# Step sizes made during the lookups, the last piece quantised later, square sums moved, scans in odd slots

**Trace summary.** How to read it: one execution, slowest core, us unless ns; L and a number is a source line. 1 busy time by engine, 2 the same in 40 slices (tenths; PEclk the granted TensorE clock), 3 DMA queues, 4 the chain that set the end, 5 groups by cost and what they waited for, 6 DMA issues and landing times.

```text
span 1858.8 us, 31486 instructions
## 1 busy us (share of the span) xinstructions
PE 1759.0 (95%) x11072; PEld 1380.7 (74%) x11072; DVE 1382.0 (74%) x1756; ACT 1096.2 (59%) x1611; POOL 587.3 (32%) x420
## 2 busy tenths in 40 slices
PE   6896789999999999999999999999999999889998
PEld 3445667777787777777777777777778787668887
DVE  6896587877777777777777777777877777648774
ACT  6864456666667666666576766666666667542111
POOL 0001233343334343434344434343343434300000
PEclk9997899999999999999999999999999999999999
DMA  7313233333324242433334334333332334321000
GB/s 177 84 24 121 79 97 103 91 102 91 102 91 110 85 134 81 122 91 101 103 93 147 114 85 129 89 105 102 91 102 91 102 91 116 98 86 42 11 11 17
DMA packets 100239, 172.45 MB, mean 93 GB/s; under 512 B 15152, under 2 KB 48176, under 8 KB 99936
## 3 DMA queue, kind: packets, MB, share of 16 engines
q1 hardware_dynamic: 99616, 169.73, 31.6%
q0 software_dynamic: 576, 2.10, 0.3%
HBM read 152.37 MB, written 2.62 MB: 83 GB/s over the span
## 4 chain that ended last, share of the span: by engine, by line
PE 77%; DVE 11%; issue 5%; ACT 3%; POOL 2%; DMA 1%; SPq 0%; DVEq 0%; POOLq 0%; ACTq 0%
PE ps_O L509 8%; PE ps_O L510 8%; PE ps_O L511 8%; PE ps_Y L620 7%; PE ps_X L509 7%; PE ps_X L511 6%; PE ps_X L510 6%; PE ps_G L511 6%; PE ps_G L509 6%; PE ps_G L510 5%; PE ps_T L605 2%; DVE acc L1309 2%; DVE gl L1112 2%; DVE fall L1331 1%; DVE mk L1151 1%
## 5 line engine op out<-in xcount | busy, mean ns | idle before, releaser
L461 POOL TENSOR_TENSOR wl_<-wraw,wh 128x512 fp32r<-128x512 f32 x256 | 370.7, 1469 | 406.4 <-ACT wh L839 406.4
L473 POOL TENSOR_TENSOR gacc<-gacc,gsq 128x512 f32<-128x512 f32 x112 | 172.6, 1541 | 538.2 <-ACT gsq L1019 538.2
L1266 DVE SCALAR_TENSOR_TENSOR xc<-ps_X,wo,xc 128x496 f32<-128x496 f32 (+2 forms) x384 | 275.4, 717 | 63.6 <-ACT xc L970 54.1
L509 PE MATMUL ps_X<-xh,wh 128*128 128x512 f32 x512 | 217.0, 424 | 12.6 <-DVE xc L1266 12.6
L509 PE MATMUL ps_O<-woh,gh 128*128 128x512 f32 x512 | 204.2, 399 | 25.9 <-DVE gl L1112 15.9
L1016 ACT ACTIVATE gh<-gg 128x512 fp32r<-128x512 f32 x128 | 80.6, 630 | 228.6 <-DVE gg L1286 228.6
L509 PE MATMUL ps_G<-xh,wh 128*128 128x512 f32 x512 | 210.6, 411 | 0.0
L511 PE MATMUL ps_X<-xh,wl_ 128*128 128x512 f32 x512 | 204.1, 399 | 0.0
L510 PE MATMUL ps_X<-xl,wh 128*128 128x512 f32 x512 | 203.4, 397 | 0.0
L510 PE MATMUL ps_O<-wol,gh 128*128 128x512 f32 x512 | 201.1, 393 | 0.0
L511 PE MATMUL ps_G<-xh,wl_ 128*128 128x512 f32 x512 | 200.8, 392 | 0.0
(11 more groups left out here) (303 smaller groups left out, 3633.3 us busy)
## 6 DMA issues: line engine op xcount, KB each, us to landing
wraw<-in_w_raw SPq DMA_DIRECT2D x130, 512.0 KB, 3.6
wo<-in_w_out SPq DMA_DIRECT2D x130, 259.5 KB, 3.7
da_rows<-row_store SPq DMA_DIRECT2D x256, 64.0 KB, 3.2
bd<-sco SPq DMA_DIRECT2D x256, 64.0 KB, 2.0
wbc<-in_w_bc SPq DMA_DIRECT2D x17, 517.0 KB, 6.0
xr<-in_x_cols SPq DMA_DIRECT2D x32, 256.0 KB, 6.2
stage<-in_w SPq DMA_DIRECT2D x4, 896.0 KB, 5.0
stage<-in_w2t SPq DMA_DIRECT2D x4, 896.0 KB, 5.3
```

The lines of the kernel that those rows point to most:

```text
L461: nc.gpsimd.tensor_tensor(wl_[:, b1, cols], wraw[:, b1, cols], wh[:, b1, cols].bitcast(F32), ALU.subtract).then_inc(wl_done, 1)
L473: nc.gpsimd.tensor_tensor(gacc[:, :], gacc[:, :], src, ALU.add).then_inc(gacc_done, 1)
L509: pe.matmul(dst, sh, mh, start=(start and i == 0), stop=False)
L1266: ins = nc.vector.scalar_tensor_tensor(out=d[:, :, k:], in0=src[:, :, :L - k], scalar=w[:, CK - 1 - k:CK - k], in1=d[:, :, k:], op0=ALU.mu ...
```

**Old kernel.**

| what | value |
|---|---|
| time, median of 3 | 1861.62 us (1860.42 to 1861.7) |
| profiled execution, its time | 1860.69 us |
| its span | 1858.8 us |
| PE busy | 1759.0 us, 95% |
| DVE busy | 1382.0 us, 74% |
| ACT busy | 1096.2 us, 59% |
| POOL busy | 587.3 us, 32% |
| TensorE's granted clock, 140 to 200 us | 0.72 |
| the same, 290 to 380 us | 1.00 |

**Task.**

```python
xq = quantise(x)            # |x| against 32 sorted thresholds -> step d, zero point z
                            # (clip(round(x / d) + z, 0, 31) - z) * d
proj = xq @ in_proj_w.T     # gate 8192, x 8192, B 8*128, C 8*128, dt 128
xBC  = silu(conv4(xBC) + conv_b)
dt   = softplus(dt + dt_bias); dA = dt * -exp(A_log)
# per chunk of 32 tokens = one sequence, 128 heads of 64, 8 groups:
scores = (C @ B.T) * exp(cum_i - cum_j) * tril * dt_j
y = scores @ xh + D * xh    # (the state between chunks is kept in the reference)
g = y * silu(gate)
g = g * rsqrt(mean over the group(g*g) + eps) * norm_w
x = x + g @ out_w.T
x = x + ffn(lora_linear(x)) # the stages behind it are not touched by the change
```

**Modification.**

- TensorE makes the first half's dt projection in the middle of the last lookup, and VectorE and ScalarE make the first half's step sizes from it behind the lookups; its turn and its store to DRAM come in slot 0 instead of slot 1.
- The last piece is quantised in slot 1 of the first group, behind its other VectorE work, and its low part follows in slot 2. The loads of acc (2 MB) and wl (1 MB), which use the same memory, are issued in slot 3.
- The second half's dt projection goes from slot 3 to 4, its VectorE work is gathered in slot 5, its turn goes from slot 6 to 7.
- The scan of a pair of slots goes from its even slot into the odd slot before; at a group's first slot it goes ahead of the y work. The load of its rows is issued in the odd slot too.
- The sums of squares go ahead of the output products in slot 1, into another PSUM bank, and what reads them goes ahead of slot 1's y work.
- The tile dts gets memory of its own among the mixer's tiles.

```diff
 woh, wol = mx("woh", [P, 2, HID], F32R), mx("wol", [P, 2, HID], F32R)
-dts = mx("dts", [P, 2, HT, H])
...
 r4 = mx("r4", [P, HT])
+dts = mx("dts", [P, 2, HT, H])
...
     plain(PIECES - 1)
-    sp.wait_ge(xl_done, PIECES)
-    sp.dma_start(acc[:, :, :], x_rows).then_inc(acc_in, 16)
-    sp.dma_start(wl[:, :, :], w2).then_inc(lin_in, 16)
...
             n = g * SLOTS + s
-            if s % 2 == 0 and not (is_at(g, 0) and s == 0):
-                if is_at(g, GROUPS) and s == 0:
+            if s == 0 and not is_at(g, 0):
+                if is_at(g, GROUPS):
                     sp.wait_ge(dat_out, 32)
-                load_rows(s // 2)
+                load_rows(0)
...
                 sp.dma_start(wbc[:, :], w_bc[d + 1]).then_inc(wbc_in, 16)
-            if is_at(g, 0) and s == 1:
+            if is_at(g, 0) and s == 0:
...
                 load_rows(0)
-                spread_scores(0)
+            if is_at(g, 0) and s == 3:
+                sp.wait_ge(xl_done, PIECES)
+                sp.dma_start(acc[:, :, :], x_rows).then_inc(acc_in, 16)
+                sp.dma_start(wl[:, :, :], w2).then_inc(lin_in, 16)
+            if s % 2 and s < SLOTS - 1:
+                load_rows((s + 1) // 2)
...
                 store_rows(1)
-            if s % 2 == 0 and not (is_at(g, 0) and s == 0):
+            if s % 2 == 0:
...
                 continue
+            if s == 1 and not is_at(g, 0):
+                root(g)
...
                 nc.gpsimd.tensor_tensor(gacc[:, :], gacc[:, :], src, ALU.add).then_inc(gacc_done, 1)
-            if s == 1 and not is_at(g, 0):
-                root(g)
...
-    def lookup(i, b):
+    def lookup(i, b, midway=None):
...
         for g in range(LG):
+            if midway and g == LG // 2:
+                midway()
...
         lookup(i, i)
-    with pe.Fori(1, PIECES // 2) as i:
+    with pe.Fori(1, PIECES // 2 - 1) as i:
...
+    def first_steps():
+        pe.wait_ge(xl_done, K)
+        pe.wait_ge(dz_done, PIECES - 1)
+        dt_projection(0)
...
+    lookup(PIECES - 2, 0)
+    lookup(PIECES - 1, 1, midway=first_steps)
...
         new_half = first or is_at(g, GROUPS)
-        if first:
-            pe.wait_ge(xl_done, K)
-            pe.wait_ge(dz_done, PIECES - 1)
-        if is_at(g, GROUPS):
-            pe.wait_ge(xl_done, PIECES)
...
                     pe.wait_ge(gate_done, n)
+                pe.wait_ge(wl_done, 2 * n + 1)
+                project(pG, wh[:, b0, HID:2 * HID], wl_[:, b0, HID:2 * HID], half).then_inc(g_proj, 1)
...
+            def turn_x():
+                pe.wait_ge(xs_done, n)
...
                     wait(pe, var_read, g)
-                pe.wait_ge(wl_done, 2 * n + 1)
-                project(pG, wh[:, b0, HID:2 * HID], wl_[:, b0, HID:2 * HID], half).then_inc(g_proj, 1)
...
-            def turn_x():
-                pe.wait_ge(xs_done, n)
                 if first and s == 1:
-                    pe.wait_ge(dtz_done, 1)
-                if first and s == 2:
                     pe.wait_ge(dat_done, 1)
-                if first and s == 4:
+                if first and s == 5:
                     pe.wait_ge(dtz_done, 3)
-                if first and s == SLOTS - 1:
+                if s == 0:
...
                 pe.wait_ge(dts_done, h + 1)
-                pe.wait_ge(xt_done, n)
+                wait(pe, xt_done, n)
...
                 wait(pe, gacc_done, SLOTS * g)
-                if own:
-                    pe.wait_ge(gate_done, n + 1)
+                pe.wait_ge(xt_done, n if own else n - 1)
                 for j in range(HT):
-                    mm = pe.matmul(pG[:, j:j + 1], gacc[:, j * P:(j + 1) * P], ones[:, 0:1],
+                    mm = pe.matmul(pT[:, j:j + 1], gacc[:, j * P:(j + 1) * P], ones[:, 0:1],
...
                     turn_x()
-                if first:
-                    dt_projection(0)
...
                     c_proj()
+                if first:
+                    turn_dt(0)
...
                     gate_projection()
-                    if first and s == 1:
-                        turn_dt(0)
-                    if first and s == 3:
+                    if s == 1 and not first:
+                        square_sums()
+                    if first and s == 4:
...
                         dt_projection(1)
-                    if first and s == 6:
+                    if first and s == SLOTS - 1:
...
                     y_products()
-                if s == 1 and not first:
+                if s == 1 and not own:
...
     high_part(c1h[:, :, :], c1s[:, :, :]).then_inc(act_chain, 1)
-    for i in range(3, PIECES):
+    for i in range(3, PIECES - 1):
...
         take_high(i - 1)
-    take_high(PIECES - 1)
...
+    dt_exp(0)
+    take_high(PIECES - 2)
+    dt_log(0)
+    take_words(PIECES - 1)
...
         first = is_at(g, 0)
-        new_half = first or is_at(g, GROUPS)
...
+            def take_turned_dt(h):
+                act.wait_ge(da_turned, h + 1)
+                wait(act, dat_out, 16 * h)
+                nc.scalar.copy(dat[:, :].rearrange("p (q j i) -> p q j i", q=NB, j=HT),
+                               pT[:, :].rearrange("p (j q i) -> p q j i", j=HT, q=NB)).then_inc(dat_done, 1)
...
                 if own:
-                    if first:
-                        dt_exp(0)
...
                     if first:
-                        dt_log(0)
+                        take_turned_dt(0)
...
-            def take_turned_dt(h):
-                act.wait_ge(da_turned, h + 1)
-                wait(act, dat_out, 16 * h)
-                nc.scalar.copy(dat[:, :].rearrange("p (q j i) -> p q j i", q=NB, j=HT),
-                               pT[:, :].rearrange("p (j q i) -> p q j i", j=HT, q=NB)).then_inc(dat_done, 1)
...
-            if own and s % 2 == 0 and not (first and s == 0):
+            if own and s % 2 == 0:
                 decays(s // 2)
-            if first and s == 1:
-                take_turned_dt(0)
-                decays(0)
-            if first and s == 4:
+            if first and s == 2:
+                take_high(PIECES - 1)
+            if first and s == 5:
...
                 dt_log(1)
-            if first and s == 6:
+            if first and s == SLOTS - 1:
...
             behind(i, g)
+        if i == 2:
+            link(nc.vector.tensor_reduce(since[:, :], upto[:, :].rearrange("p (q i) -> p i q", q=NB), AX.X,
+                                         ALU.add))
+            link(nc.vector.tensor_tensor(after[:, :, :], since[:, :].unsqueeze(1).broadcast_to([P, PH * HT, L]),
+                                         eye[:, :].unsqueeze(1).broadcast_to([P, PH * HT, L]), ALU.subtract))
...
             low_part(wl_[:, 0, :], wraw[:, 0, :], wh[:, 0, :]).then_inc(wl_done, 1)
-    for n in range(LG + LATE):
-        behind(PIECES + n // LG, n % LG)
-    take_low(PIECES - 1)
...
-    dve.wait_ge(small_in, 16 * (3 + LQ))
-    link(nc.vector.tensor_scalar(idx_f[:, :], idx_i[:, :], float(ADAPTERS - 1), 0.0, ALU.min, ALU.max))
-    nc.vector.tensor_copy(idx_f32[:, :], idx_row[:, :]).then_inc(idx_done, 1)
-    dve.wait_ge(idx_done, 1)
-    nc.vector.tensor_scalar(idx_at[:, :], idx_f[:, :], float(RANK), idx_f32[:, :], ALU.mult, ALU.add
-                            ).then_inc(idx_done, 1)
-    dve.wait_ge(act_chain, 1)
-    link(low_part(c1l[:, :, :], c1s[:, :, :], c1h[:, :, :]))
...
-    link(nc.vector.tensor_reduce(since[:, :], upto[:, :].rearrange("p (q i) -> p i q", q=NB), AX.X, ALU.add))
-    link(nc.vector.tensor_tensor(after[:, :, :], since[:, :].unsqueeze(1).broadcast_to([P, PH * HT, L]),
-                                 eye[:, :].unsqueeze(1).broadcast_to([P, PH * HT, L]), ALU.subtract))
...
+    dt_biased(0)
+    for step in range(LG - LATE, LG - 1):
+        quantise(PIECES - 2, step)
+    dt_plus_one(0)
+    take_low(PIECES - 3)
+    dt_ratio(0)
+    take_low(PIECES - 2)
...
+    def small_parts():
+        dve.wait_ge(small_in, 16 * (3 + LQ))
+        link(nc.vector.tensor_scalar(idx_f[:, :], idx_i[:, :], float(ADAPTERS - 1), 0.0, ALU.min, ALU.max))
+        nc.vector.tensor_copy(idx_f32[:, :], idx_row[:, :]).then_inc(idx_done, 1)
+        dve.wait_ge(idx_done, 1)
+        nc.vector.tensor_scalar(idx_at[:, :], idx_f[:, :], float(RANK), idx_f32[:, :], ALU.mult, ALU.add
+                                ).then_inc(idx_done, 1)
+        dve.wait_ge(act_chain, 1)
+        link(low_part(c1l[:, :, :], c1s[:, :, :], c1h[:, :, :]))
...
             dve.wait_ge(v_done, g)
-            nc.vector.tensor_scalar(v4[:, :], pG[:, 0:HT], 1.0 / GS, EPS, ALU.mult, ALU.add).then_inc(var_read, 1)
+            nc.vector.tensor_scalar(v4[:, :], pT[:, 0:HT], 1.0 / GS, EPS, ALU.mult, ALU.add).then_inc(var_read, 1)
...
                     taps((pX, pG)[i][:, :], xc[:, i, :], w, bc_step, 2 * (2 * g + i), bc_conv)
-                    if first:
-                        (dt_biased, dt_plus_one)[i](0)
+                    if first and i == 0:
+                        dt_values(0)
                 if not first:
```

(40 more changed lines are left out.)

**Forecast.** The prediction took TensorE to bound the kernel (1759.0 us busy of 1858.8). From 1861.6 us it took off 16 us in the first group and 20 us at the group boundaries, about 1826; it predicted 1827 us, range 1814 to 1843.

**Outcome.** The edit cost 0.81% of the run time.

The kernel took 1876.47 us (median of four, 1874.62 to 1878.22) against 1861.66 us before: a ratio of 1.0081, 95% interval 1.0063 to 1.0098. The prediction was 1827 us.

A forecast was written before the change was run, and what follows sets the result against it.

The forecast's parts named there:

- the odd-slot scans only move VectorE work with slack: Scans moved into odd slots: claimed only to shift VectorE work that has slack; no number given in the sum.
- The boundary's forecast of 20 us: Fifteen group boundaries: TensorE's waits for gl (10.0 us) and the scaled sums (9.9 us) both go, gaining 20 us.
- The first group's forecast of 16 us: Turn from the lookups to the first group: 25 us gained, 5, 2 and 2 us given back, net 16 us.
- The step sizes made during the lookups: Start of the first group: B projection some 4 us later, first mix products at about 170, a gain of 25 us.
- The last piece's steps ahead of the third convolution: First group: seven quantisation steps, about 7 us, ahead of the third slot's convolution cost some 5 us of waiting.
- The gathered step sizes of the second half: First group: gathering them in one slot turns 6.0 us of waits into about 8, a cost of 2 us.
- the rows behind the 3 MB load: First group: the 3 MB load in front of the da_rows loads costs about 2 us.
- The way to the other side: Late first-group VectorE work (over 25 us) and square sums waiting for gacc (about 1 us per boundary): 1868 us; slower: 0.03.

**Why the prediction was wrong.**

The prediction expected 1827 us: 16 us from the first group and 20 us from the group boundaries. The kernel took 1876.47 us, 0.8% more than before.

**The step that failed** was one sentence without a number, a term of the sum that was put at nothing: that the odd-slot scans only move VectorE work with slack. VectorE does have slack over a slot (it is busy 74% of the span), but not at the end of slot 1. There the next item in its order is the scaling and adding of the previous group's output sums, and TensorE's output products cannot start until that is done. With the scan put in front, VectorE waited for the rows 27.7 us over fifteen groups, then scanned, and TensorE's wait for the output sums went from 9.9 to 38.7 us.

**The main cause** of the slower time is this one scan, of a group's second pair of slots, in front of the output sums on VectorE, and one edit shows it. With that one scan put back behind the output sums, and all else as changed, the kernel took 1820.78 us, 55.7 us less and inside the predicted range of 1814 to 1843 us; no wait of TensorE for the output sums was left, though the scans in slots 3 and 5 stayed in their new places. With the scan left in place but its rows loaded earlier it took 1849.32 us. So 27.2 us of the 55.7 came from late rows (what the clock lost behind the longer waits is in them), and 28.5 from the scan's own time, 2.1 us there, in a place with about 0.5 us of room: with the scan put back, the output sums were done at 378.34 us and TensorE started the products behind them at 378.80. The odd-slot scans alone, on the kernel before, took 1928.44 us, 3.6% more than before.

The Trainium skill, TensorE: Matmul & The Clock Gate, section "Architectural detail: the array is 16× 32×32, not 1× 128×128", says that VectorE's queue is strictly first in, first out. The trace agrees: VectorE idled 1.68 us for the rows at 381.4 us, while the root had ended at 377.3 and the last product into ps_O at 377.5, so that the output sums had their inputs.

**Why the rows were late.** They were issued at 375.76 us, behind the score spread and loads of 512, 259.5 and 517 KB, and the last of them landed about 7 us later; from 373 to 384 us the DMA engines were 85.8% busy. The move into the odd slot had not brought this load forward: it stayed behind the same loads in SyncE's order, and started 8.95 us behind the group's score products in the changed kernel and 8.94 us behind them in the one with the boundary's moves alone, where it is still written in slot 2. Its user did move: VectorE was free for the scan 14.6 us behind the score products in the changed kernel, and came to it at 20.1 us in the other. SyncE could have issued the rows 14 us sooner: with the load ahead of the spread they went out 5.0 us ahead of the score products. I had looked for a queue in front of the rows only in the first group, where 3 MB stood before them.

**The clock added to it.** TensorE's granted clock fell behind 6 of the 15 waits for the output sums. Behind the wait of 2.5 us at 476.58 it was 0.53 for 3.5 us, nearly all of it at the 1.2 GHz level (the columns are busy time and instruction counts of PE, PEld, DVE, ACT and POOL, then granted clock, DMA share and GB/s):

```profile
476.00:477.50 1.50, 0.92 (x4) 0.82 (x5) 1.47 (x3) 0.00 (x0) 0.10 (x1) 1.00 0.00 0
477.50:481.00 3.50, 3.50 (x10) 2.24 (x8) 1.69 (x3) 2.39 (x3) 0.00 (x0) 0.53 0.00 0
481.00:483.00 2.00, 2.00 (x21) 1.67 (x21) 0.77 (x2) 0.73 (x2) 0.00 (x0) 0.97 0.00 0
```

The groups from the second on took 88.9 to 91.6 us each. Against 86.77 us with the scan put back, the fourteen groups from the second on lost 49.5 us: 36 of it is TensorE's wait for the output sums, and some 13 us is what came with those waits. I estimate 10 of the 13 for the clock, from its mean of 0.991 over the 1,200 us from 300 to 1500, and 3 for the 0.23 us that each of the fourteen waits cost beyond its own length (see the next paragraph).

**The boundary's forecast of 20 us** was right that both waits would go, and too small. With the square sums, the root and slot 0's scan moved alone, on the kernel before, both waits vanished and the kernel took 1835.69 us, 26.6 us less. The root started 6.1 us earlier in its group, not about 4. Per group the gain was 1.87 us, while the two waits that I had counted, for gl and for the output sums, come to 1.34: a wait costs more than the length in its row. From the first product of a gate projection to the first output product TensorE took 3.68 us with a wait of 0.67 in between, and 2.83 without; the output products behind it took 0.07 us longer too. That is 0.92 us for each wait, 1.84 for the two. In an unbroken run products start every 0.23 us though each row lasts 0.39, and this overlap of 0.16 us is lost at a wait; the rest is the first product behind it (0.47 to 0.5 us instead of 0.39). With the rows loaded earlier it came out alike: a wait of 1.50 us in each group, and groups 1.73 us longer than with the scan put back.

**The first group's forecast of 16 us** came out at 10.6 us. By the start times of the mix products:

- The step sizes made during the lookups: 25 us forecast at the first mix products, 22.0 measured there and 22.9 at the second slot's. The B projection moved back by 6.0 us rather than 4.
- The last piece's steps ahead of the third convolution: 5 us forecast, 9.8 measured, by the fourth slot's mix products. Here too the scan at the end of slot 1 waited for its rows, and the quantisation started only at 183.69 us. With that scan put back the cost was 5.7 us.
- The gathered step sizes of the second half and the rows behind the 3 MB load: 2 + 2 us forecast, 2.5 measured together, by the seventh slot's. The rows behind the 3 MB load were late as well (VectorE idled 8.4 us for them), but TensorE's only wait over 2 us after the third slot's convolution was the 6.9 us for gl, behind the gathered steps, where about 8 were forecast.

So 22.9 - 9.8 - 2.5 = 10.6 us.

With the one scan put back, the first group's gain was 13.5 us, and that kernel was 14.9 us faster than the one with the boundary's moves alone: what the change does outside the boundaries is worth about what was predicted.

**The way to the other side** that the prediction named came near the time (1868 us) but by another mechanism: it had the square sums wait for gacc, which never happened, and late rows in the first group only.

**What to carry to other kernels.**

Slack of an in-order engine is a matter of places, not of its busy share: before an operation is moved, read which operation of that engine comes next and who waits for it, and compare the room there (about 0.5 us here) with the moved operation's whole time, its inputs' landing included. A load should be issued when its buffer comes free, not when its user moves; here the same rows could have gone out 14 us sooner. And a part with a good forecast can be hidden by one with none: the same change, with one scan of four left where it was, is 2.2% faster than before.

**What the runs showed of the hardware.**

- How long the scan of 128x512 took depended on what GpSimd had begun before it. In the changed kernel it took 1.21 to 1.23 us in the 18 cases in which GpSimd ran nothing beside it, and 1.22 to 1.23 us in the 14 in which a GpSimd instruction began 0.09 to 1.01 us behind the scan's start. In the 30 cases in which gacc had begun 0.04 us ahead it took 2.33 us (gacc 1.29), and with the rows loaded earlier 2.08 us (gacc 1.04): each time the excess, 1.10 and 0.85 us, was 0.15 us less than what gacc had left. The Trainium skill, SBUF — State Buffer, section Who interferes with whom, says that a VectorE instruction with two SBUF inputs contends with a GpSimd instruction that reads SBUF, and that the order of issue decides which of them is held up. The trace agrees: the scan reads two SBUF tiles, and it was slow only as the second to start.
- The length of a wait did not settle by itself whether the clock fell. A wait of 1.5 us at each of fifteen boundaries never cost clock (mean 1.00 from 300 to 1500 us). Of the changed kernel's fifteen waits of 1.9 to 3.1 us six did, of 2.5 to 3.0 us, and the longest, of 3.14 us, did not. With the odd-slot scans alone all fifteen did, of 2.1 to 5.6 us. There 36.9 us more of waits for the sums went with 66 us more of time.
